# Mask through TensorE: the score banks take the mask by an identity pass, VectorE adds the bias as it landed

## The chip, the cores and the metric

The kernel runs on all 8 cores of one Trainium2 chip, one batch element on each core. The metric is the time of the slowest core in microseconds. TensorE is PE in the profile, and its weight loads are PEld; VectorE is DVE, ScalarE is ACT, GpSimd is POOL, SyncE is SP and issues all DMA.

## What is computed

Each core takes one x (128 rows of 512) and one context (128 x 512). After a layer norm of x comes cross-attention with 32 heads of 128, with a bias for each head and a mask, and then a small expert layer that adds to the result. Cut to what matters here:

```python
h_q = (rmsnorm(layernorm(x)) @ w_q.T)   # 32 heads of 128
h_k, h_v = context @ w_k.T, context @ w_v.T
score = einsum('bqhd,bkhd->bhqk', h_q, h_k) + position_bias[None]
score = softmax(where(mask, score, -inf)); score = where(mask, score, 0.0)
out = einsum('bhqk,bkhd->bqhd', score, h_v) @ w_out.T
x = x + layernorm(x) + out
x = x + experts(layernorm(x))           # top 1 of 8 experts, rank 16
```

## The kernel before, in words

The heads are worked in eight groups of four (g = 0 to 7). A group needs four weights, k, q, v and o, each 1 MB, and every weight comes in units: two of 512 KB (128 x 1024), or four of 256 KB in group 0 and for o of group 6. `UNITS` numbers the 72 units in the order of their use. A unit lands in one of 14 `raw` slots. ScalarE or GpSimd rounds it to `high` (`round_unit`, L331 and L290), VectorE subtracts to get `low` (`low_unit`, L451), and TensorE multiplies high by high, low by high and high by low (L612 to L614 for k, q and v, L624, L625 and L628 for o). There are 8 slots of `high` and `low`. The load of unit m waits until the low of unit m - 14 is made, and the rounding of unit m until TensorE has used unit m - 8.

The order of the work is the list `STEPS`, and every engine walks through it with its own part. For group g it reads: k, normalise group g - 1 (`norm`), k, q, q, turn the probabilities of g - 1 (`turn_p`), turn k, v, heads of g - 1, v, turn q, o of g - 1 (first unit), `scores` g, o of g - 1 (second unit). Rounding runs 4 to 6 units ahead of TensorE's step and the subtraction 3 to 5 (`HIGHS_AHEAD`, `LOWS_AHEAD`). Each engine works strictly in its own order.

The scores of four heads stand in two banks of PSUM, two heads in each. GpSimd has already put bias plus mask of the group into `probs` (`masked_bias`, L275), one instruction for each group, placed at the step of v's first unit. VectorE adds the scores to it and takes each row's maximum (`shift_scores`, L462), ScalarE takes the exponential (L359), VectorE normalises (`norm_probs`, L468 to L472), TensorE turns the probabilities (L695) and forms the heads (L708). ScalarE rounds the heads (L374), and VectorE subtracts for `heads_low` (`low_heads`, L477), which TensorE needs for the third pass of o (L628).

Once, after the scores of group 6, TensorE sums the router's weights (`sum_router`, L677). GpSimd makes its input, `router_part`, with three additions (L318, L319, L321). In GpSimd's order they stand behind the rounding of unit 63, the second half of o of group 5, which waits for that unit's landing. The bias of a group is loaded on SP's one queue right after the first unit of v of that group.

Of the kernel before, what the change touches and what calls it, by code (L numbers as in the profile page):

```python
# [20 lines left out]
P = 128  # L21
# [4 lines left out]
GH = 4  # L26
# [4 lines left out]
SPLIT_SLOTS = 8  # L31
WARM_UP = 18
# [88 lines left out]
def build(nc, x, ctx_t, weights, mask, bias, ln_weight, router, lora_b, out):  # L121
    with ExitStack() as ctx:
# [20 lines left out]
        bias_in = sb("bias_in", [P, 2, GH, S])  # L143
        mask_in, mask_add = sb("mask_in", [P, S], U8), sb("mask_add", [P, S])
        ident = sb("ident", [P, P])
# [21 lines left out]
        bias_loaded = [sem(f"bias_loaded{i}") for i in range(2)]  # L167
# [13 lines left out]
        bias_masked = sem("bias_masked")  # L181
# [50 lines left out]
        def _(sp):  # L232
# [8 lines left out]
            def load_bias(g):  # L241
                if g >= 2:

                    sp.wait_ge(bias_masked, g - 1)
                sp.dma_start(bias_in[:, g % 2], bias[g]).then_inc(bias_loaded[g % 2], 16)
# [22 lines left out]
        def _(pool):  # L268
            def masked_bias(g):

                pool.wait_ge(bias_loaded[g % 2], 16 * (g // 2 + 1))
                if g >= 2:

                    pool.wait_ge(probs_turned, g - 1)
                nc.gpsimd.tensor_tensor(probs[:, g % 2], bias_in[:, g % 2], mask_add[:].unsqueeze(1).to_broadcast([P, GH, S]),  # L275
                                        ALU.add).then_inc(bias_masked, 1)

# [6 lines left out]
            def round_unit(m):  # L284

                pool.wait_ge(slot_loaded[m % RAW_SLOTS], 16 * (m // RAW_SLOTS + 1))
                if m >= SPLIT_SLOTS:
# [9 lines left out]
                                    pattern=[[-1, P]], channel_multiplier=1).then_inc(ident_ready, 1)  # L297
            for e in range(E):
                last = nc.gpsimd.memset(rank[:, e:e + 1], float(E - e))
            last.then_inc(rank_ready, 1)  # L300
            for step in STEPS:
# [7 lines left out]
                if step == ("v", 0, 1, 1):  # L309
                    pool.wait_ge(mask_ready, 1)  # L310
                    masked_bias(0)
                if step[0] == "v" and step[1] and step[2] == 0:
                    masked_bias(step[1])
# [124 lines left out]
        def _(dve):  # L438
# [15 lines left out]
            def shift_scores(g):  # L454

                dve.wait_ge(bias_masked, g + 1)
                for j in range(GH):
# [3 lines left out]
                    row = probs[:, g % 2, j, :]  # L461
                    nc.vector.tensor_tensor_reduce(row, score_place(j), row, -1.0, MASKED / 2, ALU.add, ALU.min,  # L462
# [63 lines left out]
            def make_mask():  # L526
                dve.wait_ge(mask_loaded, 16)
                nc.vector.tensor_scalar(mask_add[:], mask_in[:], 1.0, MASKED, ALU.subtract, ALU.mult).then_inc(mask_ready, 1)
# [67 lines left out]
        def _(pe):  # L596
# [82 lines left out]
            def scores(g):  # L679
                pe.wait_ge(turned_moved, 2 * g + 2)  # L680
                if g:

                    pe.wait_ge(scores_shifted, g * GH)
# [117 lines left out]
```

## Time and profile before

| | |
|---|---|
| median of 3 runs | 146.03 us (145.48 to 146.54) |
| span of the profiled execution, slowest core | 143.8 us |
| spans of the 8 cores in it | 142.2 to 143.8 us |
| PE / DVE / ACT / POOL busy | 129.2 / 121.1 / 98.4 / 48.0 us |
| moved by DMA | 37.13 MB |

Of the profiled execution the span is the only time that is listed; it runs from the first to the last instruction. The runs were timed from outside, so their median is 2.2 us above the span. The rows below are from that execution, of core 5, the slowest, unless another core is named. Times in them are microseconds from the span's start, and L with a number is a line of the kernel before.

### The profile page before, as it was taken

The page shows a single profiled execution, that of the slowest core. Times are in us where ns is not written, and L with a number is a line of the kernel's source. Part 1 is how long each engine was busy: PE and PEld are TensorE (multiplying, and loading weights), DVE is VectorE, ACT ScalarE, POOL GpSimd, SP SyncE. Part 2 cuts the span into 40 slices and gives each one's busy share as a digit, 9 for nine tenths or more (in the row PEclk, how much of TensorE's full clock was granted, in tenths as well). Part 3 has the DMA queues.
Part 4 walks back from the last instruction along what each step waited for, and adds up shares of the span by engine and source line. Part 5 has one row for each costly group of instructions (what it writes and reads, how often), then busy time and mean ns, then how long its engine had stood idle before and what let it go on. Part 6 is the DMA issues. An engine that isn't in the chain of part 4 may idle for free.

```text
span 143.8 us, 2146 instructions; the slowest of 8 cores (142.2 to 143.8 us)
## 1 busy us (share of the span) xinstructions
PE 129.2 (90%) x673; PEld 105.5 (73%) x673; DVE 121.1 (84%) x229; ACT 98.4 (68%) x192; POOL 48.0 (33%) x46
## 2 busy tenths in 40 slices
PE   5828998899899989989998999999999499999892
PEld 5616786678687868777886888888887388987870
DVE  0369587999979998999979997999999999397672
ACT  4355598897597776779695798679897266494340
POOL 3014607039016802340252059004405969200000
PEclk9975799999999999999999999999999999999999
DMA  4889999999999999999999999999999960000002
GB/s 140 151 301 312 321 319 306 359 333 337 316 343 320 273 302 328 318 346 336 350 351 329 354 328 326 302 291 308 341 323 313 300 254 19 0 0 5 0 0 73
DMA packets 12683, 37.13 MB, mean 258 GB/s; under 512 B 1664, under 2 KB 1920, under 8 KB 12672
## 3 DMA queue, kind: packets, MB, share of 16 engines
q1 hardware_dynamic: 12672, 37.00, 79.4%
q8 instruction: 5, 0.08, 0.3%
q14 instruction: 6, 0.05, 0.1%
HBM read 36.73 MB, written 0.26 MB: 257 GB/s over the span
## 4 chain that ended last, share of the span: by engine, by line
DVE 41%; PE 21%; DMA 16%; issue 8%; ACT 7%; POOL 5%; SPq 1%; DVEq 0%; POOLq 0%
DVE low L451 28%; DMA raw<-in_weights 12%; DMA x_in<-in_x 4%; ACT probs L359 4%; DVE probs L472 4%; PE project_bank L612 3%; PE project_bank L614 3%; PE project_bank L613 3%; ACT high L331 3%; POOL high L290 3%; DVE factor L468 2%; DVE heads_low L477 2%; PE heads_bank L708 1%; POOL router_part L319 1%; POOL router_part L318 1%
## 5 line engine op out<-in xcount | busy, mean ns | idle before, releaser
L451 DVE TENSOR_TENSOR low<-raw,high 128x1024 fp32r<-128x1024 f32 (+1 forms) x70 | 85.2, 1255 | 7.1 <-ACT high L331 6.1
L331 ACT CAST high<-raw 128x1024 fp32r<-128x1024 f32 (+1 forms) x54 | 50.2, 950 | 7.8 <-DMA raw<-in_weights 7.8
L290 POOL TENSOR_SCALAR high<-raw 128x1024 fp32r<-128x1024 f32 (+1 forms) x18 | 25.3, 1404 | 65.9 <-DMA raw<-in_weights 62.9
L612 PE MATMUL project_bank<-high,ct_high 128*128 128x512 f32 x64 | 27.8, 435 | 4.1 <-DVE low L451 4.0
L614 PE MATMUL project_bank<-high,ct_low 128*128 128x512 f32 x64 | 25.8, 403 | 0.0
L613 PE MATMUL project_bank<-low,ct_high 128*128 128x512 f32 x64 | 25.7, 402 | 0.0
L359 ACT ACTIVATE probs<-probs,neg_max 128x128 f32<-128x128 f32 x32 | 12.5, 391 | 9.6 <-DVE neg_max L462 9.6
L612 PEld LDWEIGHTS project_bank<-high,ct_high 128*128 128x128 f32 x64 | 12.5, 195 | 7.7 <-DVE low L451 5.8
L275 POOL TENSOR_TENSOR probs<-bias_in,mask_add 128x512 f32<-128x512 f32 x8 | 15.6, 1946 | 0.0
L614 PEld LDWEIGHTS project_bank<-high,ct_low 128*128 128x128 f32 x64 | 12.4, 195 | 2.9
L613 PEld LDWEIGHTS project_bank<-low,ct_high 128*128 128x128 f32 x64 | 12.5, 196 | 1.9
L612 PE MATMUL project_bank<-high,xt_high 128*128 128x512 f32 x32 | 12.8, 400 | 0.1
L614 PE MATMUL project_bank<-high,xt_low 128*128 128x512 f32 x32 | 12.5, 390 | 0.0
L613 PE MATMUL project_bank<-low,xt_high 128*128 128x512 f32 x32 | 12.5, 390 | 0.0
L624 PE MATMUL out_bank<-high,heads_high 128*128 128x512 f32 x28 | 12.2, 436 | 0.0
L625 PE MATMUL out_bank<-low,heads_high 128*128 128x512 f32 x28 | 11.0, 394 | 0.0
L628 PE MATMUL out_bank<-high,heads_low 128*128 128x512 f32 x28 | 9.5, 407 | 1.3 <-DVE heads_low L477 1.2
L685 PEld LDWEIGHTS score_bank<-k_t,q_t 128*128 128x128 f32 x64 | 8.3, 191 | 0.6
L708 PEld LDWEIGHTS heads_bank<-probs_t,values 128*128 128x128 f32 x64 | 8.3, 191 | 0.6
L685 PE MATMUL score_bank<-k_t,q_t 128*128 128x128 f32 x64 | 8.5, 275 | 0.0
L708 PE MATMUL heads_bank<-probs_t,values 128*128 128x128 f32 x64 | 8.4, 274 | 0.0
L374 ACT CAST heads_high<-heads_bank 128x512 fp32r<-128x512 f32 x8 | 4.7, 588 | 4.8 <-PE heads_bank L708 4.8
(113 smaller groups left out, 183.4 us busy)
## 6 DMA issues: line engine op xcount, KB each, us to landing
raw<-in_weights SPq DMA_DIRECT2D x56, 512.0 KB, 17.7
raw<-in_weights SPq DMA_DIRECT2D x16, 256.0 KB, 7.6
bias_in<-in_bias SPq DMA_DIRECT2D x8, 256.0 KB, 16.7
router_sb<-in_router SPq DMA_DIRECT2D x1, 272.0 KB, 15.7
ct_in<-in_ctx_t SPq DMA_DIRECT2D x1, 256.0 KB, 2.8
x_in<-in_x SPq DMA_DIRECT2D x1, 256.0 KB, 5.9
lora_sb<-in_lora_b SPq DMA_DIRECT2D x1, 256.0 KB, 19.7
out<-y SPq DMA_DIRECT2D x2, 128.0 KB, 1.8
```

The source lines that it names most:

```text
L275: nc.gpsimd.tensor_tensor(probs[:, g % 2], bias_in[:, g % 2], mask_add[:].unsqueeze(1).to_broadcast([P, GH, S]), ALU.add).then_inc(bias_ma ...
L290: nc.gpsimd.tensor_scalar(high[:, m % SPLIT_SLOTS, columns(m)], raw[:, m % RAW_SLOTS, columns(m)], 1.0, 0.0, ALU.mult, ALU.add).then_inc(p ...
L331: nc.scalar.copy(high[:, m % SPLIT_SLOTS, columns(m)], raw[:, m % RAW_SLOTS, columns(m)]).then_inc(act_high, 1)
L359: nc.scalar.activation(probs[:, g % 2, j, :], probs[:, g % 2, j, :], ACT.Exp, bias=neg_max[:, j:j + 1], scale=-1.0, accum_out=sums[:, j:j ...
L451: nc.vector.tensor_tensor(low[:, n, cols], raw[:, m % RAW_SLOTS, cols], high[:, n, cols].bitcast(F32), ALU.subtract).then_inc(dve_low, 1)
L612: nc.tensor.matmul(project_bank(w, g)[:], rows_high[:, c, :], w_high, start=(c == 0), stop=False)
L613: nc.tensor.matmul(project_bank(w, g)[:], rows_high[:, c, :], w_low, start=False, stop=False)
L614: last = nc.tensor.matmul(project_bank(w, g)[:], rows_low[:, c, :], w_high, start=False, stop=(c == C - 1))
L624: nc.tensor.matmul(out_bank[:], heads_high[:, g % 2, head(j)], w_high, start=(g == 0 and j == 0), stop=False)
L625: nc.tensor.matmul(out_bank[:], heads_high[:, g % 2, head(j)], w_low, start=False, stop=False)
L685: last = nc.tensor.matmul(score_place(j), q_t[:, head(j)], k_t[:, head(j)], start=True, stop=True)
L708: last = nc.tensor.matmul(heads_bank[:, head(j)], values[:, g % 2, head(j)], probs_t[:, head(j)], start=True, stop=True)
```

## The change

The mask is no longer added by GpSimd. `mask_add` (0 or -1e30) is made twice side by side, 128 x 256, in the rounded type. Before the scores of the two heads of a bank, TensorE multiplies it by a rounded identity (`ident_round`) into the bank, and the scores accumulate on top: two more passes of 256 columns for each group, 16 in all. VectorE's `shift_scores` adds the bias straight from its landing buffer `bias_in`. GpSimd's eight `masked_bias` instructions are gone. The landing buffer has three slots in place of two, and a bias load waits for VectorE's `shift_scores` of three groups before, where it waited for GpSimd's sum of two groups before. `shift_scores` takes over the wait for `turn_p` of two groups before, since it is now what first writes `probs`.

```diff
--- before.py
+++ after.py
@@ -29,6 +29,7 @@
 SPLIT_SLOTS = 8
+BIAS_SLOTS = 3
 WARM_UP = 18
...
-        bias_in = sb("bias_in", [P, 2, GH, S])
-        mask_in, mask_add = sb("mask_in", [P, S], U8), sb("mask_add", [P, S])
-        ident = sb("ident", [P, P])
+        bias_in = sb("bias_in", [P, BIAS_SLOTS, GH, S])
+        mask_in, mask_add = sb("mask_in", [P, S], U8), sb("mask_add", [P, 2, S], F32R)
+        ident, ident_round = sb("ident", [P, P]), sb("ident_round", [P, P], F32R)
...
             def load_bias(g):
-                if g >= 2:
-
-                    sp.wait_ge(bias_masked, g - 1)
-                sp.dma_start(bias_in[:, g % 2], bias[g]).then_inc(bias_loaded[g % 2], 16)
+                if g >= BIAS_SLOTS:
+
+                    sp.wait_ge(scores_shifted, (g - BIAS_SLOTS + 1) * GH)
+                sp.dma_start(bias_in[:, g % BIAS_SLOTS], bias[g]).then_inc(bias_loaded[g % BIAS_SLOTS], 16)
...
         def _(pool):
-            def masked_bias(g):
-
-                pool.wait_ge(bias_loaded[g % 2], 16 * (g // 2 + 1))
-                if g >= 2:
-
-                    pool.wait_ge(probs_turned, g - 1)
-                nc.gpsimd.tensor_tensor(probs[:, g % 2], bias_in[:, g % 2], mask_add[:].unsqueeze(1).to_broadcast([P, GH, S]),
-                                        ALU.add).then_inc(bias_masked, 1)
-
...
                                     pattern=[[-1, P]], channel_multiplier=1).then_inc(ident_ready, 1)
+            pool.wait_ge(ident_ready, 1)
+            nc.gpsimd.tensor_scalar(ident_round[:], ident[:], 1.0, 0.0, ALU.mult, ALU.add).then_inc(ident_rounded, 1)
...
-                if step == ("v", 0, 1, 1):
-                    pool.wait_ge(mask_ready, 1)
-                    masked_bias(0)
-                if step[0] == "v" and step[1] and step[2] == 0:
-                    masked_bias(step[1])
...
             def shift_scores(g):

-                dve.wait_ge(bias_masked, g + 1)
+                dve.wait_ge(bias_loaded[g % BIAS_SLOTS], 16 * (g // BIAS_SLOTS + 1))
+                if g >= 2:
+
+                    dve.wait_ge(probs_turned, g - 1)
                 for j in range(GH):
                     if j % 2 == 0:
                         dve.wait_ge(scores_done, 2 * g + j // 2 + 1)
                         nc.vector.memset(gate[:, j // 2:j // 2 + 1], 0.0)
-                    row = probs[:, g % 2, j, :]
-                    nc.vector.tensor_tensor_reduce(row, score_place(j), row, -1.0, MASKED / 2, ALU.add, ALU.min,
+                    nc.vector.tensor_tensor_reduce(probs[:, g % 2, j, :], score_place(j), bias_in[:, g % BIAS_SLOTS, j, :], -1.0, MASKED / 2, ALU.add, ALU.min,
                                                    neg_max[:, j:j + 1]).then_inc(scores_shifted, 1)
...
-                nc.vector.tensor_scalar(mask_add[:], mask_in[:], 1.0, MASKED, ALU.subtract, ALU.mult).then_inc(mask_ready, 1)
+                nc.vector.tensor_scalar(mask_add[:], mask_in[:].unsqueeze(1).to_broadcast([P, 2, S]), 1.0, MASKED,
+                                        ALU.subtract, ALU.mult).then_inc(mask_ready, 1)
...
                     pe.wait_ge(scores_shifted, g * GH)
+                else:
+
+                    pe.wait_ge(ident_rounded, 1)
+                    pe.wait_ge(mask_ready, 1)
                 for j in range(GH):
-                    last = nc.tensor.matmul(score_place(j), q_t[:, head(j)], k_t[:, head(j)], start=True, stop=True)
+                    if j % 2 == 0:
+
+                        nc.tensor.matmul(score_banks[j // 2][:, 0:2 * S], ident_round[:], mask_add[:].rearrange("p n s -> p (n s)"),
+                                         start=True, stop=False)
+                    last = nc.tensor.matmul(score_place(j), q_t[:, head(j)], k_t[:, head(j)], start=False, stop=(j % 2 == 1))
```

Two places show how the instructions move. The first is TensorE's order around the scores of group 6 and the router's sum (`out_bank` takes o, `heads_bank` takes the router's sum at this place). Before:

```order
L628 MATMUL out_bank<-high,heads_low 128x512 [waits heads_low_ready]
L628 MATMUL out_bank<-high,heads_low 128x512
L685 MATMUL score_bank<-k_t,q_t 128x128 [waits scores_shifted,turned_moved]
L685 MATMUL score_bank<-k_t,q_t 128x128 x3
L677 MATMUL heads_bank<-router_part,ones 128x136 [waits heads_low_ready,ones_ready,router_part_ready]
```

And now:

```order
L620 MATMUL out_bank<-high,heads_low 128x512 [waits heads_low_ready]
L620 MATMUL out_bank<-high,heads_low 128x512
L683 MATMUL score_bank<-mask_add,ident_round 128x256 [waits scores_shifted,turned_moved]
L685 MATMUL score_bank<-k_t,q_t 128x128 x2
L683 MATMUL score_bank<-mask_add,ident_round 128x256
L685 MATMUL score_bank<-k_t,q_t 128x128 x2
L669 MATMUL heads_bank<-router_part,ones 128x136 [waits heads_low_ready,ones_ready,router_part_ready]
```

Two passes have come in, the first of them with the wait that the scores had; the router's sum still stands right behind.

The second is GpSimd's order from the sum for group 6 to its end (`slot_loaded7` is the landing of unit 63). Before:

```order
L275 TENSOR_TENSOR probs<-bias_in,mask_add 128x512 [waits probs_turned,bias_loaded0]
L290 TENSOR_SCALAR high<-raw 128x1024 [waits unit_used,slot_loaded7]
L318 TENSOR_TENSOR router_part<-router_sb 128x136 [waits router_loaded]
L319 TENSOR_TENSOR router_part<-router_sb 128x136
L321 TENSOR_TENSOR router_part<-router_part 128x136 [waits pool_step]
L290 TENSOR_SCALAR high<-raw 128x1024 [waits unit_used,slot_loaded9]
L290 TENSOR_SCALAR high<-raw 128x512 [waits unit_used,slot_loaded12]
L275 TENSOR_TENSOR probs<-bias_in,mask_add 128x512 [waits probs_turned,bias_loaded1]
```

And now:

```order
L282 TENSOR_SCALAR high<-raw 128x1024 [waits unit_used,slot_loaded1]
L282 TENSOR_SCALAR high<-raw 128x1024 [waits unit_used,slot_loaded7]
L307 TENSOR_TENSOR router_part<-router_sb 128x136 [waits router_loaded]
L308 TENSOR_TENSOR router_part<-router_sb 128x136
L310 TENSOR_TENSOR router_part<-router_part 128x136 [waits pool_step]
L282 TENSOR_SCALAR high<-raw 128x1024 [waits unit_used,slot_loaded9]
L282 TENSOR_SCALAR high<-raw 128x512 [waits unit_used,slot_loaded12]
```

The sums have left the queue, and the router's additions stand behind the same rounding with the same wait for a landing.

## Rows read from the trace of the kernel before

**Rows 1.** The page: the span, and DMA's busy share in 40 slices (tenths).

```profile
span 143.8 us, 2146 instructions; the slowest of 8 cores (142.2 to 143.8 us)
...
DMA  4889999999999999999999999999999960000002
```

**Rows 2.** The chain that ended last, 88 to 125 us: start, us, what.

```profile
91.93 17.66 DMA raw<-in_weights
...
109.67 2.07 POOL high L290
111.74 1.40 POOL router_part L318
...
114.62 0.48 POOL router_part L321
...
115.15 0.50 PE heads_bank L677 x2
```

**Rows 3.** Timeline of core 6, GpSimd and PE: start, us, instruction [idle before, releaser].

```profile
109.79 1.24 POOL L290 TENSOR_SCALAR high<-raw 128x1024 fp32r<-128x1024 f32 x1 [7.03 <-DMA raw<-in_weights]
...
112.94 1.33 POOL L321 TENSOR_TENSOR router_part<-router_part 128x136 f32<-128x136 f32 x1
...
114.33 0.50 PE L677 MATMUL heads_bank<-router_part,ones 128*128 128x136 f32 x2
```

**Rows 4.** Core 0, lines L321 and L677: duration (ns, min/median/max), first and last start.

```profile
L321 POOL TENSOR_TENSOR router_part<-router_part x1: 1332/1332/1332, 112.0 to 112.0; 128x136 f32<-128x136 f32 x1
...
L677 PE MATMUL heads_bank<-router_part,ones x2: 279/331/383, 113.4 to 113.6; 128*128 128x136 f32 x2
```

**Rows 5.** Waits of PEld in 24:83 and 113:116: us in total, times, longest.

```profile
PEld probs_bank L695 <- DVE probs L472: 2.9, 4, 1.1
PEld out_bank L628 <- DVE heads_low L477: 2.6, 3, 1.1
PEld project_bank L612 <- DVE low L451: 2.2, 4, 1.1
...
PEld heads_bank L677 <- POOL router_part L321: 2.2, 1, 2.2
```

**Rows 6.** Groups by line and form: busy us, mean ns | idle before.

```profile
L451 DVE TENSOR_TENSOR low<-raw,high 128x1024 fp32r<-128x1024 f32 x56 | 74.6, 1369 | 5.2 <-ACT high L331 4.2 <-POOL high L290 0.9
...
L275 POOL TENSOR_TENSOR probs<-bias_in,mask_add 128x512 f32<-128x512 f32 x8 | 15.6, 1946 | 0.0
...
L462 DVE CUSTOM_DVE_ANT_0 probs<-score_bank,probs 128x128 f32<-128x128 f32 x32 | 7.4, 281 | 0.0
```

**Rows 7.** Timeline of DVE and GpSimd, single instructions and runs of one.

```profile
45.46 6.56 DVE L451 TENSOR_TENSOR low<-raw,high 128x1024 fp32r<-128x1024 f32 x4
...
105.49 1.22 DVE L451 TENSOR_TENSOR low<-raw,high 128x1024 fp32r<-128x1024 f32 x1
...
99.05 1.06 POOL L290 TENSOR_SCALAR high<-raw 128x1024 fp32r<-128x1024 f32 x1 [9.25 <-DMA raw<-in_weights]
```

**Rows 8.** Windows: stretch, us, busy PE PEld DVE ACT POOL, PEclk, DMA share, GB/s.

```profile
83.60:97.70 14.10, 14.10 (x78) 12.04 (x77) 13.14 (x23) 11.18 (x22) 5.09 (x3) 1.00 1.00 307
97.70:112.10 14.40, 14.37 (x78) 11.96 (x77) 13.67 (x30) 11.96 (x22) 5.71 (x4) 1.00 0.97 323
112.10:124.60 12.50, 10.46 (x62) 8.93 (x60) 10.92 (x20) 6.56 (x17) 9.36 (x7) 1.00 0.44 150
```

**Rows 9.** DMA: median us from issue to landing; SP's waits for a slot.

```profile
raw<-in_weights SPq DMA_DIRECT2D x56, 512.0 KB, 17.7
...
SPq L238 <- DVE low L451: 37.4, 38, 3.5
```

**Rows 10.** The chain again, 131 to 137 us: four passes of 256 columns.

```profile
133.74 0.48 PE project_bank L647 x4
```

**Rows 11.** Windows near the start, in the columns of rows 8.

```profile
6.00:9.00 3.00, 0.89 (x3) 0.41 (x3) 0.88 (x2) 0.34 (x1) 0.00 (x0) 1.00 1.03 326
9.00:12.00 3.00, 1.65 (x3) 0.83 (x3) 2.81 (x9) 1.85 (x5) 1.29 (x1) 0.51 0.90 307
```

More of the change, by code:

```diff
@@ L166, in build @@
         slot_loaded = [sem(f"slot_loaded{i}") for i in range(RAW_SLOTS)]
-        bias_loaded = [sem(f"bias_loaded{i}") for i in range(2)]
+        bias_loaded = [sem(f"bias_loaded{i}") for i in range(BIAS_SLOTS)]
         ctx_loaded, x_loaded, ln_scale_loaded, mask_loaded = sem("ctx_loaded"), sem("x_loaded"), sem("ln_scale_loaded"), sem("mask_loaded")
@@ L180, in build @@
         turned, turned_moved = sem("turned"), sem("turned_moved")
-        bias_masked = sem("bias_masked")
+        ident_rounded = sem("ident_rounded")
         scores_done, scores_shifted, exps_done = sem("scores_done"), sem("scores_shifted"), sem("exps_done")
```

## The prediction

> **What bounds the kernel now.** I read the page first. DMA is busy at 9 tenths or more from about 11 to 111 us and then falls silent [rows 1], so the span has a part that feeds on loads and a tail of some 30 us that does not. Second, the chain that ended last, at the point where the one passes into the other: unit 63 was issued at 91.93 and landed 17.66 us later, at 109.59; GpSimd rounds it (109.67 to 111.74), makes its three router additions (to 115.10), and at 115.15 TensorE sums the router [rows 2]. What follows is TensorE's own work: from there to the end of the span it is 143.8 - 115.15 = 28.65 us. On core 0, the shortest span, it is 142.2 - 113.4 = 28.8 us [rows 1, 4]. So the tail is the same length on both, and what differs between cores is when the router's sum may start.
>
> Third, the same place on other cores, to see whether this is core 5's accident. On core 6 the additions end at 112.94 + 1.33 = 114.27 and the sum starts at 114.33 [rows 3]; on core 0 they end at 112.0 + 1.33 = 113.3 and it starts at 113.4 [rows 4]. On all three TensorE goes on within 0.1 us of GpSimd's last addition. On core 5 it had waited 2.2 us, so it was ready at 112.95 [rows 5].
>
> Fourth, what comes before. Between 24 and 83 us TensorE's weight loads stood idle for VectorE in three ways, 2.9 + 2.6 + 2.2 = 7.7 us [rows 5]; from 83.6 to 112 it is busy 14.10 of 14.10 and 14.37 of 14.40 us [rows 8]. VectorE is thus the bound of the first groups and TensorE of groups 5 and 6, with DMA at a share of 0.97 to 1.00 beside both [rows 8]. Loads are issued when VectorE frees a slot (SP waits 38 times for its `low`), yet each then lies 17.7 us on its way [rows 9]; at 323 GB/s [rows 8] 512 KB take 1.6 us, so some eleven units are queued at any time. A slot freed earlier lengthens the queue; it does not make a landing earlier.
>
> **GpSimd's sums go.** Eight instructions of 1.946 us mean, 15.6 us [rows 6]. GpSimd itself does not need the time: it sits idle 7 to 9 us before a rounding, for a landing [rows 3, 7]. The gain is VectorE's. A `low` takes 1.22 us when GpSimd is idle [rows 7], and 1.369 us in the mean of 56 [rows 6]; that is 56 x 0.15 = 8.3 us of lengthening, for roundings and sums together. Around 46 us, where a sum and a rounding run beside them, four take 6.56 us in place of 4.9, so 1.7 us in one group [rows 7]. The part of the sums lies between nothing and 8.3 us; I take 1 us in each of the seven groups that come before the router, since the second rounding stays. That can shorten TensorE's 7.7 us of waits, at most to nothing. I take about half, 4 us: a VectorE that runs earlier meets landings that do not, and ScalarE stands in its order behind the same landings.
>
> **VectorE's shift.** It reads the scores from PSUM and one operand from SBUF before and after, so the price stays at 281 ns [rows 6]. Its wait is now for the bias' landing. The bias is queued ahead of the second unit of v and of o, which have to land before these scores are made, so nothing is queued behind a late bias. The wait for `turn_p` of two groups before has long been met when the scores are done. The mask, made twice as wide, and the rounded identity fall into the first 20 us, on VectorE and an idle GpSimd; they cost nothing that reaches group 1, where a landing decides. On SP's queue a bias load waits for a shift of three groups before, earlier than the slots that the neighbouring loads wait for.
>
> **TensorE's passes.** No row has this pass. The nearest has 256 columns in the same rounded type: four take 0.48 us, 0.12 us each [rows 10]. The dearest near row is the router's sum, 0.50 us for two passes whose weights were not loaded ahead, 0.25 us each [rows 2]. I take 0.12 us, since here the weights are constant and the queue has work in front. Of the 16, fourteen come before the router's sum, 14 x 0.12 = 1.7 us (up to 3.5), and two, for group 7, behind it: 0.24 us (up to 0.5). In the tail nothing covers those two.
>
> **The sum.** On core 5 TensorE would be ready for the router at 112.95 - 4 + 1.7 = 110.7 (112.95 - 7.7 + 1.7 = 107.0 at best, 114.6 if VectorE gives nothing). GpSimd's additions are then what is late. They cannot start before unit 63 is rounded, and this can't be before 109.67. From there it took 115.10 - 109.67 = 5.4 us on core 5 and 4.5 us on core 6 [rows 2, 3]; free of VectorE it would be 1.06 for the rounding [rows 7] and three times 0.48 [rows 2], 2.5 us. I take 4.7: the lengthening comes from VectorE's `low` of units 61 and 62, which landed just before unit 63 and so have to be made at that moment however far ahead VectorE is. That gives 114.4 in place of 115.15, 0.75 us less; the two passes in the tail give back 0.24. The span goes from 143.8 to 143.3 us, and the median from 146.03 to **145.5 us**. A measurement of this kernel can tell about 1%, 1.5 us, from no change; this lies within it.
>
> **The rivals.**
>
> *The router comes free.* If VectorE is so far ahead that `low` of 61 and 62 are done before GpSimd starts, the additions end at 109.67 + 2.5 = 112.2, TensorE being ready before. Then the span is 112.2 + 0.24 + 28.65 = 141.1, a gain of 2.7: 143.3 us, or 144.5 if one of the two, at 1.22 us, still collides. For it: 1 us for each group is a lot. Against it: the landings of 61 and 62 lie one and two units ahead of 63's. Chance 0.18.
>
> *The landing moves.* If requests and not the memory bounded DMA, earlier slots would bring unit 63 forward and TensorE's own arrival at 110.7 would count: 4.4 us less, 0.24 back, 141.8 us. Against it stand the queue of eleven units and the share of 1.00. Chance 0.04. The Trainium skill (HBM Reference, its specifications) puts a core's share at about 358 GB/s with both cores of a domain streaming; the windows here show 307 and 323, below it. By that figure unit 63 could land some 10 us earlier, an estimate from the page, and no row shows this kernel near it.
>
> *The passes are not covered.* On core 6 TensorE has no spare wait at the router [rows 3]. If VectorE gives it less than 1.7 us in the groups before, the fourteen passes push the router's sum there, and the span of core 6, 114.33 + 28.65 = 143.0, becomes 143.0 + 1.7 + 0.24 = 144.9, 1.1 us over the slowest core now: 147.1 us, and up to 149.2 at 0.25 us a pass. The point is 1.7 us of stalls removed; against it, 7.7 are there on core 5. Chance 0.08.
>
> *The clock falls at the router.* TensorE's wait there grows from 2.2 to some 3.7 us. The 2.2 us left the granted clock at 1.00 [rows 8]; at 6 to 9 us, with TensorE busy 0.89 of 3 us, it was granted 0.51 in the next 3 us, half of 2.4 GHz [rows 11]. A stretch of 3 us at half costs 1.5 us: 147.0. Chance 0.05. The Trainium skill (TensorE: Matmul & The Clock Gate, Part 1) says that the throttled state is the default and activity releases it; rows 11 agree.
>
> *The change does not do what it says.* If the roundings alone lengthen VectorE, nothing moves but the tail: 146.3. Chance 0.05.
>
> **How the numbers follow.** The forecast has the remaining 0.6, with 144.7 to 146.6 as its own range (additions done 4.0 us after 109.67, or 5.4 with passes at 0.25). For 8 in 10 I go down into the first rival, to 143.6, and up to 147.0, its own upper end with 0.4 for the scatter of the runs; outside lie most of the landing, of the uncovered passes and of the clock, and the lowest part of the first rival. Faster by over 1%: the first two rivals and a little of the forecast, 0.24. Slower by over 1%: the passes and half of the clock, 0.11. Within: 0.65.
>
> **What would show it.** Each step has its place in the profile after. VectorE's mean `low` should fall from 1.369 towards 1.25 us, and TensorE's waits for VectorE between 24 and 83 us to about half. The mask's passes should stand 0.12 us apart. Unit 63 should land at 109 to 110 us as now, with GpSimd's additions 4 to 5.4 us behind, and TensorE should wait for them 2 us or more on every core. From the router's sum to the end it should be 28.9 us. The forecast is wrong if the landing has moved, if the additions end within 3.5 us of it, if TensorE arrives last, or if the tail has grown by more than 0.5 us.

## The result, and the profile after

The changed kernel takes 148.05 us (median of 6 runs, 146.82 to 148.57), the kernel before on the same chip 145.5 us (6 runs, 145.26 to 146.54). The ratio is 1.0167, with a 95% interval of 1.0116 to 1.0218: it is slower, by 1.2 to 2.2%, where the prediction said no change. Ratios with an interval are formed only from the runs in which both halves of the chip ran alike, so they are not quite the quotients of the medians, and the traced run of the changed kernel, with its three long cores in one half, is not among those behind 1.0167. The profiled execution has a span of 145.9 us on core 3, the slowest, where before it was 143.8 on core 5 [rows 1].

First the spans, core by core, with the mean granted clock. Before, they all lay between 142.2 and 143.8 us. Now they are spread:

```profile
core 0: 144.7 us, clock 0.965
core 1: 145.1 us, clock 0.965
core 2: 142.4 us, clock 0.976
core 3: 145.9 us, clock 0.977
core 4: 142.2 us, clock 0.976
core 5: 142.8 us, clock 1.000
core 6: 141.2 us, clock 0.976
core 7: 143.4 us, clock 0.999
```

Five cores are between 141.2 and 143.4, within the spread of before or below it (four of them are shorter than the same core before, core 7 is 1.0 us longer). Three are at 144.7 to 145.9, and they make the time. What sets these three apart stands in the waits of TensorE around the router's sum, here of cores 3, 1, 4 and 6 in this order (us in total, times, longest):

```profile
PE heads_bank L669 <- POOL router_part L310: 3.2, 1, 3.2
PE heads_bank L669 <- POOL router_part L310: 3.5, 1, 3.5
PE heads_bank L669 <- POOL router_part L310: 2.9, 1, 2.9
PE heads_bank L669 <- POOL router_part L310: 1.8, 1, 1.8
```

Core 0 has the row of core 3, and on cores 2, 5 and 7 the wait is 1.3, 1.3 and 1.7 us. In the kernel before only core 5 waited here (2.0 us by this row; the 2.2 of [rows 5] is that of its weight load):

```profile
PE heads_bank L677 <- POOL router_part L321: 2.0, 1, 2.0
```

On its seven other cores TensorE came last, at 113.4 to 114.3 us. Now it arrives at 110.4 to 112.8, earlier on every core than on the same core before: by 0.5 us on core 5, by 0.8 to 3.8 on the others. So seven cores wait longer than before (core 5 waits less), and the three slow cores are the three that waited longest. What the wait did is in the windows, in the columns of [rows 8]. On core 3:

```profile
109.60:112.00 2.40, 1.38 (x12) 1.14 (x10) 2.40 (x6) 0.28 (x1) 2.40 (x2) 1.00 1.03 279
112.00:114.10 2.10, 0.00 (x0) 0.00 (x0) 2.10 (x11) 1.66 (x8) 2.02 (x4) 0.85 1.00 310
114.10:120.00 5.90, 5.83 (x15) 4.72 (x16) 3.86 (x5) 1.22 (x2) 1.03 (x2) 0.50 0.46 176
```

On core 0:

```profile
112.00:114.10 2.10, 0.07 (x1) 0.07 (x1) 2.06 (x10) 1.55 (x8) 2.02 (x3) 1.00 1.04 352
114.10:116.00 1.90, 1.90 (x7) 1.57 (x8) 1.58 (x3) 1.22 (x2) 0.89 (x1) 0.67 0.89 292
116.00:118.00 2.00, 2.00 (x6) 1.52 (x6) 2.00 (x2) 0.00 (x0) 0.00 (x0) 0.50 0.36 145
```

And on core 6:

```profile
112.00:114.10 2.10, 1.77 (x9) 1.52 (x10) 2.10 (x6) 2.10 (x10) 1.51 (x2) 1.00 0.99 362
114.10:116.00 1.90, 1.90 (x10) 1.58 (x9) 1.83 (x4) 0.69 (x2) 0.47 (x2) 1.00 0.92 331
```

The reader is to compare PEclk, the third column from the right. On core 3 TensorE does nothing from 112.0 to 114.1, and when the router's input is there it works for 5.9 us at 0.50, that is at 1.2 GHz, with 15 matmuls in that time. On core 0 the clock holds through the wait, falls within 2 us after it, and is back near 1.00 (0.96) from 118 to 120 us; core 1 does much the same. On core 6, after 1.8 us of waiting, it stays at 2.4 GHz and makes 10 matmuls in 1.9 us. On the page of core 3 the fall stands in the 32nd and 33rd slices, in tenths, here TensorE's busy share and under it its clock:

```profile
PE   5578999969999999989999999999994799999892
...
PEclk9999999999999999999999999999999559999999
```

The chain around the hand-over reads as in [rows 2], with the half clock behind it: the three passes that stand 0.23 us apart elsewhere stand 0.43 apart.

```profile
91.00 17.95 DMA raw<-in_weights
...
109.03 1.70 POOL high L282
110.72 1.40 POOL router_part L307
...
112.63 1.50 POOL router_part L310
...
114.17 0.82 PE heads_bank L669 x2
115.00 0.43 PE project_bank L604
```

From the router's sum to the end it is 145.9 - 114.17 = 31.7 us on core 3. On cores 0 and 1, by the same reading, it is 30.7 and 30.5. On the five others it is 28.8 to 28.9, and in the kernel before 28.7 to 28.9 on all eight. So the price is 1.8, 1.6 and 2.8 us on cores 0, 1 and 3. The three sums start at 114.03, 114.64 and 114.17; with 28.9 behind them they would have ended at 142.9, 143.5 and 143.1, and the slowest core would have been at 143.5 us in place of 145.9. That is 2.4 us in one execution, beside 148.05 - 145.5 = 2.55 between the medians. The other five runs have no trace, but their spans and mean clocks are listed: in each of them the slowest core has a mean clock of 0.953 to 0.965, where the five traced cores that kept their clock at the router have 0.976 to 1.00. A mean does not tell where the clock was low, so this fits the reading and does not prove it.

The rest of the change came in near its size. VectorE on core 5, in the columns of [rows 6]: the subtraction, the shift, and the row factor of the softmax:

```profile
L440 DVE TENSOR_TENSOR low<-raw,high 128x1024 fp32r<-128x1024 f32 x56 | 72.0, 1324 | 4.4 <-ACT high L320 4.2
...
L453 DVE CUSTOM_DVE_ANT_0 probs<-score_bank,bias_in 128x128 f32<-128x128 f32 x32 | 7.4, 285 | 0.0
...
L459 DVE TENSOR_SCALAR factor<-sums 128x4 f32<-128x4 f32 x8 | 3.0, 380 | 0.0
```

The factor of the kernel before, on the same core, whose row was not shown:

```profile
L468 DVE TENSOR_SCALAR factor<-sums 128x4 f32<-128x4 f32 x8 | 5.0, 619 | 0.0
```

`low` fell from 1369 to 1324 ns, less than forecast (2.6 us in all); its 14 instructions of half the size fell from 799 to 686 ns (1.6 us), the factor from 619 to 380 ns (2.0 us), and the shift stayed (281, 285). On this core VectorE is busy for 115.8 us in place of 121.1, 5.3 less, or 0.7 us for each of the eight sums, where 1 was taken. That the factor fell because of the sums is not shown: of the four slow ones before (1.0 us and more), only one lay beside a sum. TensorE's weight loads between 24 and 83 us wait, on core 5, for VectorE like this:

```profile
PEld probs_bank L695 <- DVE probs L463: 2.0, 2, 1.3
PEld project_bank L604 <- DVE low L440: 0.9, 2, 0.7
```

2.9 us in place of 7.7 [rows 5]. And the mask's passes, in PE's timeline of core 3 ahead of the wait (start, length, instruction):

```profile
109.69 0.28 PE L683 MATMUL score_bank<-mask_add,ident_round 128*128 128x256 f32 x1
109.81 0.61 PE L685 MATMUL score_bank<-k_t,q_t 128*128 128x128 f32 x4
110.17 0.36 PE L683 MATMUL score_bank<-mask_add,ident_round 128*128 128x256 f32 x1
110.37 0.61 PE L685 MATMUL score_bank<-k_t,q_t 128*128 128x128 f32 x4
114.17 0.60 PE L669 MATMUL heads_bank<-router_part,ones 128*128 128x136 f32 x1 [3.19 <-POOL router_part L310]
```

From the start of a pass to that of the scores behind it, it is 0.12 us for the first and 0.20 us for the second of a group. The last row shows the wait again, 3.19 us.

One thing has to be known for the times below. On the four chips of the later comparisons the granted clock is 0.81 in stretches between 25 and 122 us on most cores, with the change and without it. TensorE then arrives at the router up to 6 us later. The kernel before takes 147.9 to 148.5 us there in place of 145.5, the changed kernel 148.5 and 148.9 on the two of these chips where it ran, in place of 148.05. Only runs of one comparison are set against each other.

### The profile page after: what moved, and what is told of

Same layout as the page of the kernel before. It is cut to its first block, busy times and chain, and to the rows that moved or that the text cites. A ratio compares the mean times of both kernels' runs of the same rounds, so it can differ in the third digit from the quotient of the medians.

```text
span 145.9 us, 2165 instructions; the slowest of 8 cores (141.2 to 145.9 us)
## 1 busy us (share of the span) xinstructions
PE 132.7 (91%) x689; PEld 109.5 (75%) x689; DVE 115.4 (79%) x229; ACT 98.8 (68%) x192; POOL 30.2 (21%) x39
## 4 chain that ended last, share of the span: by engine, by line
DMA 42%; PE 23%; DVE 18%; ACT 8%; POOL 3%; issue 3%; DVEq 0%; SPq 0%; ACTq 0%; POOLq 0%
DMA raw<-in_weights 42%; DVE low L440 13%; ACT high L320 3%; ACT probs L348 3%; PE project_bank L604 3%; PE project_bank L606 3%; PE project_bank L605 3%; PE out_bank L616 1%; DVE probs L463 1%; PE out_bank L617 1%; PE out_bank L620 1%; PE score_bank L685 1%; PE heads_bank L708 1%; POOL high L282 1%; POOL router_part L310 1%
## 5 line engine op out<-in xcount | busy, mean ns | idle before, releaser
L440 DVE TENSOR_TENSOR low<-raw,high 128x1024 fp32r<-128x1024 f32 (+1 forms) x70 | 83.0, 1221 | 12.7 <-ACT high L320 10.8
L282 POOL TENSOR_SCALAR high<-raw 128x1024 fp32r<-128x1024 f32 (+1 forms) x18 | 22.4, 1247 | 86.0 <-DMA raw<-in_weights 66.7
L604 PE MATMUL project_bank<-high,ct_high 128*128 128x512 f32 x64 | 29.0, 453 | 2.4 <-DVE low L440 2.4
L606 PE MATMUL project_bank<-high,ct_low 128*128 128x512 f32 x64 | 26.8, 418 | 0.0
L605 PE MATMUL project_bank<-low,ct_high 128*128 128x512 f32 x64 | 26.7, 417 | 0.0
L604 PEld LDWEIGHTS project_bank<-high,ct_high 128*128 128x128 f32 x64 | 13.1, 205 | 5.8 <-DVE low L440 3.8
L605 PEld LDWEIGHTS project_bank<-low,ct_high 128*128 128x128 f32 x64 | 13.3, 207 | 2.1
L685 PE MATMUL score_bank<-k_t,q_t 128*128 128x128 f32 x64 | 9.4, 274 | 0.0
L329 ACT COPY k_rows<-project_bank 128x512 f32<-128x512 f32 x8 | 4.7, 584 | 6.2 <-PE project_bank L606 6.2
L604 PEld LDWEIGHTS project_bank<-high,xt_high 128*128 128x128 f32 x32 | 6.1, 192 | 2.3 <-DVE low L440 0.9
```

Of the source, the lines that this page charges most:

```text
L282: nc.gpsimd.tensor_scalar(high[:, m % SPLIT_SLOTS, columns(m)], raw[:, m % RAW_SLOTS, columns(m)], 1.0, 0.0, ALU.mult, ALU.add).then_inc(p ...
L440: nc.vector.tensor_tensor(low[:, n, cols], raw[:, m % RAW_SLOTS, cols], high[:, n, cols].bitcast(F32), ALU.subtract).then_inc(dve_low, 1)
L604: nc.tensor.matmul(project_bank(w, g)[:], rows_high[:, c, :], w_high, start=(c == 0), stop=False)
L605: nc.tensor.matmul(project_bank(w, g)[:], rows_high[:, c, :], w_low, start=False, stop=False)
L606: last = nc.tensor.matmul(project_bank(w, g)[:], rows_low[:, c, :], w_high, start=False, stop=(c == C - 1))
L685: last = nc.tensor.matmul(score_place(j), q_t[:, head(j)], k_t[:, head(j)], start=False, stop=(j % 2 == 1))
```

## Experiments

Two theories stood against each other. "Clock": TensorE, made earlier by VectorE's relief, idles so long at the router that the granted clock falls, and the tail pays. "Passes": the new passes and the changed waits cost the time themselves.

**Keeping TensorE at work, or undoing one part.** Four kernels ran together. The filler:

```diff
             def sum_router():
+                for n in range(16):
+                    nc.tensor.transpose(probs_bank[:, 0:S], ident[:], ident[:])
                 pe.wait_ge(router_part_ready, 1)
```

> The changed kernel with 16 transposes of the identity into the idle probabilities' bank, on TensorE between the scores of group 6 and the router's sum; everything else stays. Theory 'clock': the changed kernel is slower because TensorE now stands idle over 3 us before the router's sum on some cores (3.2 to 3.5 us on cores 0, 1, 3) and its granted clock then falls to half. With 16 x 0.11 = 1.75 us of that idle filled, no core falls, every core needs about 28.9 us from the router's sum to its end, the slowest core has a span of about 143.3 us (router's sum at 114.4), and the ratio to the kernel before is about 1.00. Rival 'passes': the 16 mask passes cost TensorE 1.9 us that VectorE does not give back; then the filler changes nothing or adds to it, and the ratio stays at 1.017 or above.

GpSimd's sums kept, into a scratch buffer that nobody reads:

```diff
+            def masked_bias(g):
+                pool.wait_ge(bias_loaded[g % BIAS_SLOTS], 16 * (g // BIAS_SLOTS + 1))
...
+                nc.gpsimd.tensor_tensor(scratch[:], bias_in[:, g % BIAS_SLOTS], mask_add[:, 0, :].bitcast(F32).unsqueeze(1).to_broadcast([P, GH, S]), ALU.add).then_inc(bias_masked, 1)
...
+                if step[0] == "v" and step[1] and step[2] == 0:
+                    masked_bias(step[1])
```

> The changed kernel with GpSimd's eight sums of bias and mask put back at their old places, written into a buffer that nobody reads. Theory 'clock': VectorE is held up again as before, TensorE comes to the router's sum about as late as before or later by the passes, its wait there is under 2.5 us on every core, no clock falls, and the ratio is 1.00 to 1.01, so faster than the changed kernel although GpSimd does more. Rival 'passes': the passes cost the same and nothing is relieved, ratio 1.017 or above (up to 1.03, since VectorE is slower as well).

The kernel before with the 16 passes, overwritten by the scores:

```diff
...
+                    if j % 2 == 0:
+                        nc.tensor.matmul(score_banks[j // 2][:, 0:2 * S], ident_round[:], mask_pair[:].rearrange("p n s -> p (n s)"), start=True, stop=True)
                     last = nc.tensor.matmul(score_place(j), q_t[:, head(j)], k_t[:, head(j)], start=True, stop=True)
```

> The kernel before, with the 16 identity passes added to TensorE ahead of the scores and overwritten by them; GpSimd's sums and VectorE's part stay. Theory 'clock': without VectorE's relief TensorE comes to the router's sum no earlier, no clock falls, and what the passes cost alone is the 0.24 us behind the router's sum plus what of the 1.7 us ahead of it is not covered: ratio 1.002 to 1.008. Rival 'passes': the whole 1.9 us shows, ratio 1.013 or above.

The changed kernel without the passes (it leaves the mask out of the result):

```diff
-                    if j % 2 == 0:
-                        nc.tensor.matmul(score_banks[j // 2][:, 0:2 * S], ident_round[:], mask_add[:].rearrange("p n s -> p (n s)"), start=True, stop=False)
-                    last = nc.tensor.matmul(score_place(j), q_t[:, head(j)], k_t[:, head(j)], start=False, stop=(j % 2 == 1))
+                    last = nc.tensor.matmul(score_place(j), q_t[:, head(j)], k_t[:, head(j)], start=True, stop=True)
```

> The changed kernel without the 16 identity passes: the mask is left out of the computation, all else stays. Theory 'clock': TensorE has 1.7 us less to do before the router's sum, arrives earlier still, waits 3 to 5 us there on most cores, and the clock falls on most of them; the ratio stays at 1.01 to 1.02 although work is left out. Rival 'passes': the 1.9 us come back, ratio about 1.00 to 1.004.

The kernel before took 148.49 us on this chip (7 runs, 147.39 to 149.93), the four 150.28, 149.59, 149.82 and 147.27, without an interval. The slowest cores are those that arrive late, at 115 to 118 us, on which no wait is left; so the times do not decide between the theories. Two expectations of "clock" missed: the filler was to bring the ratio to about 1.00 and came out 1.2% over the kernel before, and the kernel without passes was to stay slow, but none of its cores waited over 0.8 us. The other two came out at 1.007 (sums kept, as "clock" had it) and 1.009 (before with passes, between the ranges of the two theories). What can be read is single cores. With the filler and with the sums kept, cores 0 and 1 had the full clock from 32 us up to the router. Core 0 with the filler, TensorE's timeline:

```profile
109.87 0.61 PE L687 MATMUL score_bank<-k_t,q_t 128*128 128x128 f32 x4
110.31 1.91 PE L666 MATMUL probs_bank<-ident 128*128 128x128 f32 x16
113.56 0.50 PE L671 MATMUL heads_bank<-router_part,ones 128*128 128x136 f32 x2 [1.33 <-POOL router_part L310]
```

It arrives at 110.31, idles for 1.33 us only, keeps its clock, and is at the end 28.9 us later. Core 0 with GpSimd's sums kept:

```profile
113.15 0.61 PE L701 MATMUL score_bank<-k_t,q_t 128*128 128x128 f32 x4
115.03 0.50 PE L685 MATMUL heads_bank<-router_part,ones 128*128 128x136 f32 x2 [1.27 <-POOL router_part L326]
```

The last four score matmuls start at 113.15 in place of 109.87: GpSimd's sums alone cost TensorE 3.3 us on the way to the router, with the same passes (3.4 us on core 1). That is the relief that the prediction put at 4 us. The other term, in the kernel before with the passes: cores 0 and 1 arrive at 114.35 and 115.50 with no wait. In the trace of the kernel before, the same cores of the first chip start the sum at 113.41 and 113.93 with no wait, 0.9 and 1.6 us earlier, beside the 1.7 us taken for fourteen passes. So without the relief the passes are not covered; these are two cores of two chips, and the size is rough.

**The same on another chip.** The changed kernel, the filler, and a version in which GpSimd makes the router's additions early, ahead of the rounding of unit 63, after the change and before it:

```diff
-                if step == ("scores", ROUTER_GROUP):
+                if step == ("v", ROUTER_GROUP, 0, 2):
                     pool.wait_ge(router_loaded, 16)
```

> The changed kernel itself, so that it stands beside the next three on one chip. Theory 'clock': on each core where TensorE waits over 3 us for the router's sum the granted clock falls to half behind it, and from the sum to the end such a core needs 30.5 to 32 us in place of 28.9; ratio to the kernel before 1.01 to 1.02. Where the sum is not waited for that long on any core, the ratio is 1.00 to 1.005. Rival 'passes': the tail is 28.9 us on every core, and TensorE reaches the router's sum later than in the kernel before.

> The changed kernel with 16 transposes of the identity between the scores of group 6 and the router's sum, once more. Theory 'clock': no core's clock falls at the router, 28.9 us from the sum to the end on every core, ratio 0.995 to 1.005 and faster than the changed kernel beside it by 1% or more. Rival 'passes': as slow as the changed kernel or slower by up to 1.75 us.

> The changed kernel with GpSimd's three router additions moved ahead of the rounding of unit 63, to the step of v's first unit of group 6, so that TensorE no longer waits for them. Theory 'clock' with the floor at unit 63: TensorE goes on as soon as the scores of group 6 are done, at 110.2 to 112.7 us in place of 112.3 to 114.6; no clock falls; the slowest core has a span of 141 to 142 us, ratio 0.98 to 0.99. Rival 'passes': the router was never the bound, the ratio stays at 1.017.

> The kernel before with the same move of the three router additions. If the floor at unit 63 bounded it as well, core 5 gains the 2.2 us that it waited and the others 0 to 1 us (VectorE's heads_low is next late there): slowest span 141.5 to 142.5 us, ratio 0.985 to 0.995, above that of the changed kernel with the same move by what VectorE's relief is worth less the passes' 1.9 us. If the router was not the bound, the ratio is 1.00.

Against 148.04 us for the kernel before (27 runs): the changed kernel 148.93, ratio 1.0039 (0.997 to 1.0109); with the filler 150.09 (no interval); with early additions 148.56, 1.002 (0.9979 to 1.0061); the kernel before with early additions 148.11, 1.001 (0.9975 to 1.0045). So here the change costs nothing that can be told. The windows of the changed kernel on core 3 say why:

```profile
26.00:36.00 10.00, 10.00 (x48) 8.22 (x47) 9.93 (x21) 8.16 (x17) 2.59 (x2) 0.81 1.00 341
...
104.00:119.00 15.00, 15.00 (x81) 12.81 (x81) 14.32 (x30) 10.20 (x20) 4.50 (x5) 0.96 0.83 277
```

TensorE is busy all the time, at 0.81 for much of it, and passes the router without a wait, at 116.83; the router's input had been ready at 113.17. Its tail is 28.9 us. Over the eight cores the longest wait is 0.6 us and the tail 28.8 to 29.1, none with the half clock. The filler adds some 1.8 us to an engine that is last, and loses, where 0.995 to 1.005 was expected. The gains expected of early additions, 1 to 2% after the change and 0.5 to 1.5% before it, did not come either, as nothing waits at the router. Late arrival and a tail of 28.9 us is what "passes" had said of the changed kernel here, so its trace does not part the theories; the ratio of 1.017 that "passes" had for early additions lies outside the interval.

**A long wait on every core.** To make the wait independent of the chip, six additions into a scratch buffer were put among GpSimd's three, behind the next unit's rounding. In a second kernel TensorE works through that same wait. In a third the six additions stand in the kernel before. `EXTRA` is 6, `LATE_UNIT` 65; of the diff the part on `sum_router` is the second kernel's alone.

```diff
...
+                    round_unit(LATE_UNIT)
                     pool.wait_ge(router_loaded, 16)
                     nc.gpsimd.tensor_tensor(router_part[:, 0, :], router_sb[:, 0, :], router_sb[:, 1, :], ALU.add)
+                    for n in range(EXTRA):
+                        nc.gpsimd.tensor_tensor(extra[:, n, :], router_sb[:, 0, :], router_sb[:, 1, :], ALU.add).then_inc(extra_made, 1)
...
             def sum_router():
+                for n in range(EXTRA + 1):
+                    if n:
+                        pe.wait_ge(extra_made, n)
+                    for i in range(24 if n == 0 else 5):
+                        nc.tensor.transpose(probs_bank[:, 0:S], ident[:], ident[:])
```

> The changed kernel, with six more additions into a scratch buffer among GpSimd's router additions, behind the rounding of the next unit, so that TensorE waits for the router some 5 to 10 us on every core, however late it arrives. 'Clock': with idle times above 3.2 us the granted clock falls to half of 2.4 GHz after the router's sum on nearly every core, and from that sum to the end it takes 30.5 to 32 us in place of 28.9. 'Passes': the tail does not depend on what TensorE did before it, 28.9 us, and only the start of the sum moves.

> The same with the same late router, and TensorE kept at work in the wait: 24 transposes of the identity into a free bank when it arrives (about 2.6 us), and five more after each of GpSimd's six scratch additions. 'Clock': the router's sum starts when it does in the kernel with the long idle wait, within 1 us, but the granted clock stays and the tail is 28.6 to 29.2 us, so the span is 1.6 to 3 us shorter although TensorE does more. 'Passes': same tail as in the kernel with the idle wait, and the span no shorter.

> The kernel before the change, with the same six scratch additions ahead of the end of the router's: no mask passes, GpSimd's sums of bias and mask in place. 'Clock': the long wait alone is enough, the granted clock falls to half behind it and the tail grows from 28.6 to 30.2 to 31.7 us. 'Passes': the tail of the kernel before stays at 28.6 us, as it has no passes.

One run each: 155.15, 154.32 and 156.0 us. TensorE's timeline at the router on core 5, with the long wait:

```profile
121.58 0.82 PE L676 MATMUL heads_bank<-router_part,ones 128*128 128x136 f32 x2 [5.67 <-POOL router_part L317]
122.04 0.79 PE L611 MATMUL project_bank<-high,ct_high 128*128 128x512 f32 x1
```

With the wait filled:

```profile
115.43 6.06 PE L676 MATMUL probs_bank<-ident 128*128 128x128 f32 x54
121.47 0.50 PE L681 MATMUL heads_bank<-router_part,ones 128*128 128x136 f32 x2
121.72 0.48 PE L611 MATMUL project_bank<-high,ct_high 128*128 128x512 f32 x1
```

The sum starts at the same time, 121.58 and 121.47, and the same matmul behind it takes 0.79 and 0.48. Windows on core 5, with the long wait, in the same columns:

```profile
115.80:121.40 5.60, 0.11 (x1) 0.00 (x0) 4.35 (x15) 1.66 (x8) 5.52 (x8) 0.95 0.12 47
121.40:124.40 3.00, 2.82 (x8) 2.36 (x9) 0.71 (x1) 1.22 (x2) 0.13 (x1) 0.50 0.00 0
```

With the wait filled:

```profile
115.80:121.40 5.60, 5.60 (x53) 5.45 (x50) 3.80 (x15) 1.66 (x8) 5.52 (x9) 1.00 0.12 45
121.40:124.40 3.00, 3.00 (x15) 2.46 (x15) 1.14 (x1) 1.22 (x2) 0.02 (x1) 1.00 0.00 0
```

The kernel before, with the long wait:

```profile
115.80:121.40 5.60, 0.00 (x0) 0.00 (x0) 4.10 (x15) 1.65 (x8) 5.52 (x9) 0.74 0.10 40
121.40:124.40 3.00, 2.65 (x7) 2.26 (x8) 0.54 (x1) 1.22 (x2) 0.30 (x1) 0.50 0.00 0
```

Eight matmuls in 3 us at 0.50, or fifteen at 1.00. The other engines have little to do beside either (VectorE 0.71 and 1.14 us, ScalarE 1.22 in both), and no DMA runs. All eight cores (the tail is from the router's sum to the end):

| kernel | wait at the router, us | granted clock behind it | tail, us |
|---|---|---|---|
| changed, long wait | 5.2 to 5.8 | 0.50 on 8 of 8 cores | 30.3 to 31.8 |
| the same, wait filled | none shown | 1.00 on 8 of 8 | 28.8 to 29.1 |
| before the change, long wait | 5.6 to 6.0 | 0.50 on 8 of 8 | 30.1 to 31.4 |

Both kernels with the idle wait pay 1.4 to 2.9 us behind it (against 28.9 us, and 28.7 in the kernel before), the one without mask passes included. "Passes" is out as the cause of the longer tail. The spans (median over the cores 152.3 us with the wait idle, 150.7 with it filled) differ by 1.6 us, although the filled kernel makes 54 transposes more. Each of the three ran once; the evidence is the eight cores of each trace.

**Is there a faster version?** With early additions TensorE never waits at the router.

> The changed kernel with GpSimd's router additions ahead of the rounding of unit 63, so that TensorE finds them made. 'Clock': no idle at the router, no half clock, tail 28.9 us; where TensorE's clock is undisturbed it arrives at 110.3 to 112.7, the spans are 139.5 to 141.7 and the time 142 to 144 us, 1 to 2.5% under the kernel before; where the granted clock is below 1 in stretches before the router, TensorE arrives late and the time is that of before within 1%. 'Passes': slower than before by 1.5% even so.

> The changed kernel again. 'Clock': where the granted clock is 1.00 up to the router, TensorE waits there 1.3 to 3.7 us, the clock falls to half on the cores that wait over 3.2 us, and the time is 1 to 2% over the kernel before; where it is 0.81 in stretches, TensorE arrives last, nothing falls, and the time is that of before within 1%. 'Passes': slower by 1.5% in both cases.

> The changed kernel with GpSimd's router additions ahead of the rounding of unit 63, on the same chip. 'Clock': no wait at the router; where the granted clock is 1.00 up to there, the spans are 139.5 to 141.7 and the time 1.5 to 2.5% under the kernel before; where it is 0.81 in stretches, the time of before within 1%. 'Passes': as slow as the changed kernel.

> The changed kernel with GpSimd's router additions ahead of the rounding of unit 63, on a further chip. 'Clock': where the granted clock is 1.00 up to the router, spans of 139.5 to 141.7 us and a time 1.5 to 2.5% under the kernel before; where it is 0.81 in stretches, the time of before within 1%. 'Passes': slower than before by 1.5%.

Early additions: 147.81 us against 148.09 before (ratio 0.9999, 0.9959 to 1.0039); then 148.84 against 147.91 and 147.67 against 148.25, without an interval. The changed kernel: 148.46 against 147.91 (1.0026, 0.9992 to 1.0059), where "passes" expected 1.5% of loss. On all these chips cores with the clock at 0.81 end last, and TensorE's own work is the bound. On the last chip, though, cores 0 and 1 were nearly free of it. Core 0, TensorE's timeline at the router:

```profile
110.17 0.61 PE L685 MATMUL score_bank<-k_t,q_t 128*128 128x128 f32 x4
110.62 0.40 PE L669 MATMUL heads_bank<-router_part,ones 128*128 128x136 f32 x2
```

No wait, and 28.8 us from there to the end; the spans of cores 0 and 1 in the profiled run are 139.4 and 141.1 us. Over the runs there the median span of core 0 is 139.9 us (9 runs) against 143.6 for the kernel before (7 runs), and of core 1 140.1 against 143.2: 3.1 to 3.7 us less where the clock is nearly full, in the range expected, 139.5 to 141.7. A chip on which all eight cores have the full clock did not come up again, so that this version beats the kernel before on such a chip was not shown. On the chips at 0.81 it neither wins nor loses.

## Why the prediction was wrong, point by point

*GpSimd's sums go; VectorE and TensorE gain.* Right in size. Weight loads wait 2.9 us in place of 7.7 (forecast: about half); keeping the sums costs 3.3 us at the router (forecast 4). The mean of `low` was to fall towards 1.25 us and fell to 1.324; of the 5.3 us that VectorE gained on core 5 about half lies there.

*VectorE's shift.* Right, 285 ns.

*TensorE's passes.* 0.12 us in the queue for the first of a group and 0.20 for the second, 0.32 us a group where 0.24 was taken. The two in the tail were not covered, and on the cores that kept their clock it is 28.8 to 28.9 against 28.7 to 28.9 us.

*The landing.* Right: unit 63 is there at 107.8 to 110.0 us on the eight cores, 108.95 on core 3, where before it was 108.7 to 109.7. In the chain it was issued at 91.00 in place of 91.93 and took 17.95 us in place of 17.66. (Against the sentence that no row comes near 358 GB/s: the windows do not, but the page before has single slices of up to 359.)

*GpSimd's additions set the router's sum.* Right: they end 4.5 to 5.5 us behind the landing (forecast 4.7; 5.2 to 5.5 on the three cores whose clock fell), and TensorE waits on every core; it arrived at 110.4 to 111.2 on five cores (forecast 110.7), at 112.2 to 112.8 on three. One of the three is core 5, for which the 110.7 was worked out: it came at 112.65. "2 us or more on every core" missed on cores 2, 5, 6 and 7, at 1.3 to 1.8.

*The tail of 28.9 us.* **This step failed.** The sum put 28.9 us behind a wait which the same text had growing from 2.2 to some 3.7 us. It knew what such a wait might do: the rival "the clock falls at the router" names the place, the cause and the half clock. It gave it a chance of 0.05 and a price of 1.5 us, and left it out of the sum. The runs show the fall on all three cores that waited 3.2 us or more, at a price of 1.6, 1.8 and 2.8 us, and on all sixteen core traces of the long-wait kernels. So 1.5 us was near the price of cores 0 and 1; on core 3, which sets the time, TensorE worked at 0.50 for 5.9 us, where 3 was taken. The rows at hand said that 2.2 us of idling leave the clock at 1.00 [rows 8] and that it was at half after a thinner start [rows 11]; 3.7 lay outside everything that the trace had shown to be harmless, so 0.05 had no support in them. With the 2.8 us of core 3 the forecast of 145.5 us becomes 148.3, beside 148.05 measured. The prediction had named the sign itself: a tail that grows by more than 0.5 us.

The Trainium skill (TensorE: Matmul & The Clock Gate, Part 1) says that the throttled state is the default and that activity releases it. The filled wait agrees: 54 transposes, whose result nobody reads, kept 1.00 where the idle wait left 0.50.

*The other rivals.* The router did not come free (its additions ended 4.5 us or more behind the landing), the landing did not move, and the passes were covered, as in the first chip's trace TensorE waits on every core. The change does what it says: it relieved VectorE by 5.3 us on core 5.

What stays open: of the six runs behind the median one has a trace, so that the other five lost their time at the same place is inferred from it, from their mean clocks and from the long-wait kernels, not seen.

## What to carry to other kernels

Time won on an engine that then has to wait for a transfer is not merely lost: if the engine is TensorE and the wait grows longer than any that the trace shows to be harmless, the work behind it can run at half the clock, and the tail pays what nothing hides. Before making TensorE earlier, look for the place where it will wait instead, and make that wait short (move the awaited work ahead, here the router's three additions) or fill it. Read the granted clock core by core: the slowest core alone does not show that five others kept their clock, and that four of them had gained.

## What the runs showed of the hardware that was not expected

On the chip of the first comparison, the five cores that had waited 1.3 to 2.9 us at the router kept the full clock, and those that had waited 3.2, 3.2 and 3.5 us went on at 0.50. On core 3 the clock fell during the wait itself (0.85 over 112.0 to 114.1; 0.74 in the long wait of the kernel before). On cores 0 and 1 it was 1.00 through the wait and fell only after TensorE had gone back to work (0.67 over 114.1 to 116.0 on core 0). Cores 0 and 3 both waited 3.19 us and paid 1.8 and 2.8 us: the length of the wait alone does not set the price.

On the later chips the granted clock was 0.81 in stretches, whichever kernel ran, with two neighbouring cores in step and full speed in between. The Trainium skill (TensorE: Matmul & The Clock Gate, Part 1) describes a peak-current limit of 13/16 once three cores of a die run dense matmuls; 0.81 is that share. Here it was not met on the first chip, where the same kernels ran on all eight cores, and on the others it came and went while TensorE's busy share stayed at 1.00. A change of 2 us at the router showed on the first chip and did not on the chips at 0.81.
